# A convolution, attention and expert layer on one core: the loop over images written out, and VectorE's steps placed in other slots

### What is the reference?

```python
x = x + conv3x3(_gn(x), conv_weight) + conv_bias            # 128 -> 128 channels, padding 1
t = _to_tokens(x)                                            # (32, 1024, 128)
# attention on u = _ln_t(t), 16 heads of 8, queries = keys = values
q = ring(u + rx_theta)                                       # products of cosines
ctx = softmax(q @ q.T / sqrt(8)) @ q
x1 = _ln(u + ctx @ w_comb.T + b_comb, g1, beta1)
zf = cos(x1[..., :8]) * cos(ry_theta)
t = t + _ln(x1 + relu(zf @ w1.T + b1) @ w2.T + b2, g2, beta2)
# experts on v = _ln_t(t): 8 experts, the 2 best by softmax(v @ router_w + router_b)
t = t + sum_over_best_2(p * (v @ expert_w + expert_b))
```

### What does the change do?

The loop has one trip of 27 steps. In slots 42 to 63 the expert jobs begin at slot 43, the gates are turned at 45, and their bias jobs lie at 47 and 49. Several of VectorE's steps get other slots: the image passes go to slots 1 to 3 of the next step, the second half of the layer-0 normalisation to slot 4, and the cosine passes begin in slot 12. GpSimd makes the angles at the beginning of a step, behind `feature_ready`. The group moments are cut in two. The comparisons of the ranking are kept in bf16.

```diff
-STEADY_FIRST, STEADY_END, UNROLL, BODIES = 2, IMAGES - 3, 3, 9
+STEADY_FIRST, STEADY_END, UNROLL, BODIES = 2, IMAGES - 3, 3, 27
...
-    jobs += [(43, "finish", "turn_gates", 0, 0)]
-    jobs += [(44 + i, "finish", "expert_bias", i, 0) for i in range(2)]
+    jobs += [(45, "finish", "turn_gates", 0, 0)]
+    jobs += [(47 + 2 * i, "finish", "expert_bias", i, 0) for i in range(2)]
     jobs += [(at, "finish", "expert", n // 2, n % 2)
-             for n, at in enumerate((46, 47, 48, 49, 52, 53, 54, 55, 56, 57, 58, 59, 61, 62, 63))]
+             for n, at in enumerate((43, 44, 46, 48, 52, 53, 54, 55, 56, 57, 58, 59, 61, 62, 63))]
...
-        ahead_of = sb("ahead_of", [128, BLOCKS, EXPERTS, EXPERTS])
-        tied = sb("tied", [128, BLOCKS, EXPERTS, EXPERTS])
+        ahead_of = sb("ahead_of", [128, BLOCKS, EXPERTS, EXPERTS], BF16)
+        tied = sb("tied", [128, BLOCKS, EXPERTS, EXPERTS], BF16)
...
             def mix(base, where, blk):
-                pool.wait_ge(job_taken, base + (where["expert", blk, 1] + 1))
+                behind = [("expert", blk, 1)] + ([("expert_bias", blk // 4, 0)] if blk < BLOCKS - 1 else [])
+                pool.wait_ge(job_taken, base + (max(where[which] for which in behind) + 1))
...
                         pool.wait_ge(feature_ready, finish + 1)
+                    make_angle(keyed, keyed_phase, 0)
+                    make_angle(keyed, keyed_phase, 1)
                     bias_residuals(keyed, keyed_phase, 0)
                     bias_residuals(keyed, keyed_phase, 1)
...
-                if "conv" in stages:
-                    make_angle(conv, conv_phase, 0)
...
-                if "conv" in stages:
-                    make_angle(conv, conv_phase, 1)
...
-            def normalise(layer, at, half, source, target):
+            def normalise(layer, at, half, source, target, quarters=range(4)):
                 dve.wait_ge(rstd_ready[layer], 2 * at + (half + 1))
-                for blk in range(4 * half, 4 * half + 4):
+                for blk in range(4 * half + quarters.start, 4 * half + quarters.stop):
...
-                        if group == 42:
+                        if group == 48:
                             divide_sums(step, 0)
-                        if group == 43:
-                            divide_sums(step, 1)
-                        if group == 48:
-                            divide_sums(step, 2)
-                        if group == 49:
-                            turn_context(0)
-                        if group in (52, 53):
-                            if group == 52:
-                                made("combine", 0, 1)
-                            token_moments(1, attended, range(2 * group - 104, 2 * group - 102), group == 53)
-                        if group == 61:
-                            normalise(1, step, 0, attended, normed1).then_inc(normed1_ready, 1)
+                        if group == 49:
+                            divide_sums(step, 2)
+                        if group == 50:
+                            turn_context(0)
+                        if group in (53, 54):
+                            if group == 53:
+                                made("combine", 0, 1)
+                            token_moments(1, attended, range(2 * group - 106, 2 * group - 104), group == 54)
+                        if group == 57:
+                            divide_sums(step, 1)
+                        if group == 59:
+                            normalise(1, step, 0, attended, normed1, range(0, 2))
+                        if group == 60:
+                            normalise(1, step, 0, attended, normed1, range(2, 4)).then_inc(normed1_ready, 1)
...
-                        if group == 50:
+                        if group == 51:
                             made("turn_tokens", 1, 0)
                             split_normed3(1)
...
                         if group == 42:
                             weigh_experts(finish)
-                            split_gates(finish)
                         if group == 43:
-                            unscale_gates()
+                            unscale_gates(finish)
+                            split_gates()
                     if "keys" in stages:
-                        for part, at in enumerate((1, 2, 4, 6, 11, 17, 18, 19, 20, 23, 24), 1):
+                        if group == 4:
+                            normalise(0, keyed, 1, tokens[keyed_kept], normed[keyed_kept]).then_inc(normed_ready, 1)
+                        for part, at in enumerate((12, 12, 13, 14, 16, 17, 17, 18, 19, 20, 23, 24)):
                             if group == at:
                                 cosine_part(part, keyed)
...
-                        if group in (43, 44):
-                            channel_moments(pre, group - 43)
-                        if group == 51:
-                            group_moments()
+                        if group in (44, 45):
+                            channel_moments(pre, group - 44)
+                        if group in (55, 56):
+                            group_moments(group - 55)
                     if "conv" in stages:
-                        if 45 <= group < 48:
-                            if group == 45:
-                                made("tokens", 1, 0)
-                            token_moments(0, tokens[kept], range(2 * group - 90, 2 * group - 88), group == 46)
-                        if group == 50:
-                            token_moments(0, tokens[kept], range(6, 8), True)
-                        if group in (54, 55):
-                            normalise(0, conv, group - 54, tokens[kept], normed[kept]).then_inc(normed_ready, 1)
+                        for part, at in enumerate((46, 47, 50, 52)):
+                            if group == at:
+                                if part == 0:
+                                    made("tokens", 1, 0)
+                                token_moments(0, tokens[kept], range(2 * part, 2 * part + 2), part % 2 == 1)
+                        if group == 61:
+                            normalise(0, conv, 0, tokens[kept], normed[kept], range(0, 2))
                         if group == 62:
-                            cosine_part(0, conv)
-                    if "pre" in stages and 58 <= group < 61:
-                        normalise_image(pre, group - 58)
+                            normalise(0, conv, 0, tokens[kept], normed[kept], range(2, 4)).then_inc(normed_ready, 1)
+                        if 1 <= group < 4 and not (isinstance(step, int) and conv == 0):
+                            normalise_image(conv, group - 1)
```

More of the change, by code:

```diff
@@ L180, in conv_hybrid @@
         is_earlier = sb("is_earlier", [128, EXPERTS, EXPERTS])
+        is_earlier16 = sb("is_earlier16", [128, EXPERTS, EXPERTS], BF16)
         extremes = sb("extremes", [128, 3, 2])
@@ L408, in step_program @@
                     move_keys(1)
-                if "pre" in stages:
-                    if "conv" in stages:
-                        sp.wait_ge(job_taken, base + where["conv", 1, 6] + 1)
-                    else:
-                        wait(sp, job_taken, base)
+                if "conv" in stages and ("pre" in stages or "attend" not in stages):
+                    sp.wait_ge(job_taken, base + where["conv", 1, 6] + 1)
                     sp.dma_start(image[:], x[step + OFFSET["pre"], :, :]).then_inc(image_loaded, 16)
@@ L711, in step_program @@
                 finish, keyed, conv, pre = (step + OFFSET[stage] for stage in ("finish", "keys", "conv", "pre"))
-                finish_phase, keyed_phase, conv_phase = ((phase + OFFSET[stage]) % UNROLL
-                                                         for stage in ("finish", "keys", "conv"))
+                finish_phase, keyed_phase = ((phase + OFFSET[stage]) % UNROLL for stage in ("finish", "keys"))
                 if "tail" in stages:
@@ L740, in step_program @@
                     layer_rstd(0, conv, 1)
+                if "finish" in stages:
+                    mix(base, where, 2)
+                    mix(base, where, 3)
+                if "attend" in stages:
+                    layer_rstd(1, step, 0)
                 if "pre" in stages:
@@ L745, in step_program @@
                                             ALU.pow).then_inc(group_rstd_ready, 1)
-                if "finish" in stages:
-                    mix(base, where, 2)
-                if "conv" in stages:
-                    make_angle(conv, conv_phase, 0)
-                if "finish" in stages:
-                    mix(base, where, 3)
-                if "conv" in stages:
-                    make_angle(conv, conv_phase, 1)
-                if "attend" in stages:
-                    layer_rstd(1, step, 0)
                 if "finish" in stages:
@@ L813, in channel_moments, with group_moments @@
                     link(nc.vector.bn_aggr(channel_stats[:], pixel_stats[:].rearrange("p a s -> p (a s)")))
-            def group_moments():
```

(29 more changed lines are left out.)

### What does the profiler show before the change?

The page is one execution under the profiler, slowest core; times in us unless marked ns, Lnnn a source line. Parts: engine busy times, 40 slices in busy tenths (PEclk is TensorE's granted clock), DMA queues, the critical chain, the costliest instruction groups (busy, mean ns, idle before and its releaser), DMA issues.

```text
span 4497.7 us, 89727 instructions
## 1 busy us (share of the span) xinstructions
PE 4128.3 (92%) x32580; PEld 1307.7 (29%) x32580; DVE 3407.3 (76%) x7788; ACT 3899.4 (87%) x4129; POOL 1888.1 (42%) x2058
## 2 busy tenths in 40 slices
PE   1899999999999999999999999999999999999994
PEld 0222233333223333223332222332223333223222
DVE  6368787778877777888777787777787777787655
ACT  0799999989989989899999989998899999999990
POOL 1124443344443344443345444345444345454324
PEclk7999999999999999999999999999999999999996
DMA  2011111101111101111101111101111101111100
GB/s 58 20 38 48 43 39 48 39 29 43 48 34 48 45 24 43 48 34 48 46 22 43 48 34 48 47 22 42 48 34 48 48 29 35 48 40 37 43 15 10
DMA packets 82297, 176.00 MB, mean 39 GB/s; under 512 B 6288, under 2 KB 7640, under 8 KB 81856
## 3 DMA queue, kind: packets, MB, share of 16 engines
q1 hardware_dynamic: 79568, 169.24, 11.6%
q10 hardware_dynamic: 2288, 0.92, 0.1%
HBM read 86.18 MB, written 83.89 MB: 38 GB/s over the span
## 4 chain that ended last, share of the span: by engine, by line
PE 60%; DVE 19%; ACT 12%; issue 6%; POOL 1%; DMA 1%; SPq 0%; DVEq 0%; ACTq 0%; POOLq 0%
PE sums_acc L476 26%; ACT probs L636 12%; PE scores L456 9%; PE bank L503 8%; PE bank L567 7%; PE bank L551 6%; DVE normed_of L864 3%; DVE hidden L1083 2%; DVE normed L864 1%; PE bank L517 1%; DVE turned L1062 1%; DVE tokens_of L1060 1%; PE bank L529 1%; DVE normed L997 1%; DVE context L1018 1%
## 5 line engine op out<-in xcount | busy, mean ns | idle before, releaser
L636 ACT ACTIVATE probs<-scores 128x1024 f32<-128x1024 f32 x4096 | 3897.7, 1035 | 483.5 <-PE scores L456 432.9
L476 PE MATMUL sums_acc<-probs,values 128*32 128x512 f32 x16384 | 2102.5, 604 | 1.0 <-DVE sums L1009 0.7
L456 PE MATMUL scores<-queries,keys 32*128 32x512 f16 x8192 | 809.6, 385 | 61.5 <-ACT probs L636 41.1
L686 POOL TENSOR_TENSOR hidden<-hidden 128x512 f32<-128x512 f32 x256 | 353.9, 1382 | 1039.4 <-DVE hidden L1083 1039.4
L476 PEld LDWEIGHTS sums_acc<-probs,values 128*32 128x32 f32 x16384 | 365.2, 108 | 625.6 <-issue 553.7
L661 POOL TENSOR_TENSOR variance<-token_stats,eps 128x4 f32<-128x4 f32 x256 | 103.0, 403 | 1055.1 <-DVE token_stats L856 1055.1
L567 PE MATMUL bank<-w_expert,normed 128*128 128x512 f16 x1500 | 414.1, 385 | 105.3 <-DVE hidden L1083 64.6
L456 PEld LDWEIGHTS scores<-queries,keys 32*128 32x128 f16 x8192 | 206.0, 91 | 934.7 <-ACT probs L636 591.6
L1083 DVE TENSOR_TENSOR hidden<-bank,gates_unscaled 128x512 f32<-128x512 f32 x500 | 343.2, 686 | 163.4 <-PE bank L567 148.8
L503 PE MATMUL bank<-padded,w_conv 128*128 128x512 f16 x1674 | 417.2, 389 | 50.0 <-DVE padded L847 50.0
L864 DVE TENSOR_SCALAR normed<-attended,token_stats,rstd 128x128 f32<-128x128 f32 x512 | 200.0, 453 | 120.9 <-POOL rstd L663 120.9
(11 more groups left out here) (208 smaller groups left out, 4100.9 us busy)
## 6 DMA issues: line engine op xcount, KB each, us to landing
key_rows<-turned SPq DMA_DIRECT2D x128, 256.0 KB
query_rows<-turned SPq DMA_DIRECT2D x128, 256.0 KB
keys<-key_rows SPq DMA_DIRECT2D x128, 256.0 KB
queries<-query_rows SPq DMA_DIRECT2D x128, 256.0 KB
image<-in_x SPq DMA_DIRECT2D x32, 512.0 KB, 3.6
out_image<-image_out SPq DMA_DIRECT2D x32, 512.0 KB, 3.0
sums<-in_conv_w SPq DMA_DIRECT2D x1, 576.0 KB, 5.3
probs<-in_expert_w SPq DMA_DIRECT2D x1, 512.0 KB, 7.7
```

The source lines that it names most:

```text
L456: last = nc.tensor.matmul(scores[pair % 3][:, head % 2 * HALF:(head % 2 + 1) * HALF], keys[rows, quad, 128 * blk:128 * (blk + 1)], queries ...
L476: last = nc.tensor.matmul(sums_acc[STRIP * head:STRIP * (head + 1), :], values[:, blk, 8 * (quad // 2) + 2 * head + quad % 2, :], probs[:, ...
L636: nc.scalar.activation(probs[:, at % RING, :], scores[at % 3][:, :], ACT.Exp, scale=SCORE_SCALE).then_inc(probs_ready, 1)
L686: link(nc.gpsimd.tensor_tensor(pair[:, 0, :], pair[:, 0, :], pair[:, 1, :], ALU.add))
```

### What were the times without the change?

| | before |
|---|---|
| median of 3 runs | 4516.88 us |
| the profiled execution's own time | 4499.47 us |
| its span | 4497.7 us |
| TensorE matmul busy | 4128.3 us (92%) |
| ScalarE busy | 3899.4 us (87%) |
| VectorE busy | 3407.3 us (76%) |
| GpSimd busy | 1888.1 us (42%) |
| granted TensorE clock, mean | 0.98 |

### What was predicted before the run?

TensorE was taken to bound the kernel, stopping in slots 42 to 63 for its only job bank. 4517 - 124 (stops gone) + 62 (new waits) - 5 (loop) = 4450 us, range 4370 to 4510 us.

### Did it help?

Change in run time: -1.7%.

The changed kernel takes 4435.22 us (median of 4 runs, 4434.23 to 4435.8), against 4516.91 us before: 0.9829 of it, 95% interval 0.9802 to 0.9856.

What follows compares the result with a forecast made beforehand.

Steps and rivals of the forecast that it cites:

- 62 us on the slots: New slots over some 31 steps: 124 us of TensorE's stops to go, less 62 us of new waits.
- 5 us on the loop: Loop written out: TensorE's waits of 2.4 us at each of two jumps back, 4.8 us in all, to go.
- the stops in slots 42 to 63: TensorE's waits there for VectorE to empty its only job bank: about 4 of 4.5 us a step to go.
- slot 3 would cost 0.9 to 1.7 us: Slot 3: TensorE's convolution waits 0.9 to 1.7 us for the last image pass, moved behind the token moments.
- the price of slots 12 to 16: Cosine chain beside the emptying of the hidden jobs: if passes stretch by 0.7 us, TensorE loses about another 1 us.
- the forecast had 2: TensorE's new waits from the moved passes, in slot 3 and slots 12 to 16: 2 us a step, 62 us in all.

### Why the time came out inside the forecast, and three of its terms did not hold

The change saved 82 us (4516.9 to 4435.2 us), and timed one part at a time the saving has three sources. Writing the loop out alone brought 4518.2 to 4500.3 us, 18 us. Loading the second image behind the first convolution and no longer behind all earlier jobs brought 27 us more, to 4472.8 us; taken back alone in the changed kernel it cost 26.7 us. The new slots brought the last 38 us. The forecast of 4450 us (4370 to 4510 us) came near the total, but by other parts: it had put 62 us on the slots, 5 us on the loop and nothing on the loading. The slots gave 24 us less than that, the loop and the loading 13 and 27 us more. That these nearly cancelled is luck.

**That the stops in slots 42 to 63 would go held.** The forecast took 4 us a step for what VectorE's lighter load there would free. The three stops of TensorE that it had counted (between the expert jobs, for the combine job and for the keys) were 44.8 + 30.4 + 19.0 = 94.2 us in 21 steps before; 15.4 us are left, 3.8 us a step less. With the stop for the gates (13.5 us), which went too, it is 4.4 us.

**That slot 3 would cost 0.9 to 1.7 us held.** The convolution that begins there now waits 1.22 us in each step for the last image pass, which took 1.64 us beside GpSimd.

**The step that failed by size was the price of slots 12 to 16, put at another 1 us a step.** With slot 12 cleared the kernel took 80.7 us less, 2.6 us in each of 31 steps. The forecast named the right place and the right load on VectorE (GpSimd's new angle passes, the cosine passes beside the hidden jobs), but it left out that the values' copies stand ahead of the cosine passes and that all of it stands ahead of the emptying of the features. The copies took 2.25 us beside GpSimd's bias passes, which follow the angle passes, against 0.49 us at 77 us into the run; then came two cosine passes of 0.68 and 0.69 us; TensorE waited 1.78 us a step. With the smaller waits the new stops are 37.5 + 25.7 + 6.5 + 3.3 = 73.0 us in 21 steps, 3.5 us a step where the forecast had 2. On top, the stop came with half the clock in 19 steps; such a step takes 133.6 us and one at the full clock 132.4 us, some 23 us in all, which the forecast did not have. The Trainium skill, in "SBUF — State Buffer", section "Who interferes with whom", has it that VectorE's copies in a 2-port mode and GpSimd hold a shared pair of ports against each other for a whole instruction. The trace agrees: GpSimd's last pass ran from 2117.37 to 2118.70 us, and the copies that began at 2116.61 us ended at 2118.86 us.

That slot 12 holds this loss was shown by clearing it: with the copies two slots earlier and the cosine passes later, the stop vanished, the clock stayed full, and the kernel took 4354.5 us against 4435.2 us.

**What the new slots are worth depends on the kernel they are held against.** They freed 4.4 us a step, 136 us in 31 steps, and their new stops of 3.5 us a step took 108 us back, the lower clock not counted. At the full clock a step takes 132.4 us with them. With the old slots and the loop written out it takes 133.7 us or 133.0 us, by whether GpSimd or VectorE goes first in a race of two passes: TensorE's stop for the combine job is 1.84 us in the one case and 1.13 us in the other. So the slots gain 38 us by the medians with only the loop written out as the base (4500.3 to 4461.9 us), but 6 us against a traced execution of the old slots in which the stop was short (4441.9 us, with the loop written out and the new loading, to 4435.8 us).

**The step that was left out was the start.** The forecast had no term for the new rule by which images are loaded. In the kernel before, VectorE sat idle for 26.10 us at 77 us into the run, waiting for an image whose load was issued only at 92.75 us, behind all jobs and key transfers of the steps ahead; the changed kernel issues it at 42.13 us. The trace of the first 110 us shows it. That omission (27 us too little saved) and the price of slot 12 (too little lost) lay on opposite sides, which is why the total came out close.

**The loop was put at 5 us, and the timed executions differ by 18 us.** The trace has two waits of 2.4 us at the jumps. Beside them, steps that are alike in the stop for the combine job and at the full clock take 0.3 us less with the loop written out (133.3 to 133.0 us, and 134.0 to 133.7 us), 8 us in 27 steps; the forecast had looked at the jumps alone. That makes 13 of the 18 us. Why a step inside the loop is longer, and what the other 5 us are, stays open: no trace of a longer execution of the loop kernel was caught.

### What carries over to other kernels?

Where one buffer hands work from engine to engine, what counts of a moved instruction is what it now stands ahead of: list, for the slot that receives it, which emptying of the buffer comes next and what else is there, with the times those take beside the other engines. Read the first few per cent of the trace on their own, since a one-time wait of 27 us there weighs as much as 0.9 us in each of 31 steps. Before two traces are compared, see that the same stops have the same length in both: a race between two engines can settle one way or the other. And check a sum by its parts: a total inside the range can hide an omitted gain and an underpriced loss of the same size.

### What was not expected of the hardware?

A stop of TensorE of 1.78 us came with some 3 us at 0.52 of the clock in 19 of 31 steps, while the stop of 1.22 us in the same steps came with the full clock. In the kernel with slot 12 cleared, where the 1.22 us stops stayed, no stretch was below 0.99. With the old slots, written out, the stop for the combine job was 1.84 to 2.15 us in 28 steps, and 11 of them had a stretch; with the new loading it was as long in 1 and 2 of 28 steps of two traces, and no stretch came. So a stop of that length may or may not cost clock, and in the changed kernel a step that pays takes 1.2 us more, on top of the wait itself.

Two passes of VectorE and GpSimd that begin within 0.01 us of each other can go either way. With the old slots this made one VectorE pass 0.69 or 1.82 us long, and TensorE's stop behind it 1.13 or 1.84 us.
